# A cross-attention block: the turn of the row maxima with a stationary operand of 128 columns

## The diff under test

The buffer of the parts grows from 12 to 128 columns per query tile, all set to zero once in the opening; VectorE still writes the first 12. The turn's matmul takes all 128 columns as its stationary operand and so writes 128 partitions of `side`, of which ScalarE still reads 12.

```diff
--- before.py
+++ after.py
@@ -287,7 +287,7 @@
         v_sb = [sb(f"v_sb{s}", [P, KT, VW]) for s in range(2)]
         chunk_max = sb("chunk_max", [P, M_ROWS, NCH])
         neg_max = sb("neg_max", [P, QT, 4])
-        neg_parts = sb("neg_parts", [P, QT, PARTS, 4], BF16)
+        neg_parts = sb("neg_parts", [P, QT, P // 4, 4], BF16)
         shift_parts = sb("shift_parts", [PARTS * 4, LQ], BF16)
         ident_bf = sb("ident_bf", [P, P], BF16)
         probs = sb("probs", [P, 2, 4 * LQ])
@@ -989,6 +989,7 @@
 
             def prologue():
                 nc.vector.memset(inverse[:, :, :], 0.0)
+                nc.vector.memset(neg_parts[:, :, :, :], 0.0)
                 for stage in range(STAGES):
                     x_moments(0, stage)
                 for use in range(NCH + 1):
@@ -1100,7 +1101,7 @@
                     ins = nc.tensor.transpose(side[:, P * t:P * t + rows], place_of[0:rows, t, P * j:P * (j + 1)],
                                               ident[0:rows, 0:rows])
                 elif kind == "turn":
-                    ins = nc.tensor.matmul(side[0:4 * PARTS, P * i:P * (i + 1)],
+                    ins = nc.tensor.matmul(side[:, P * i:P * (i + 1)],
                                            neg_parts[:, i, :, :].rearrange("p a h -> p (a h)"), ident_bf[:, :],
                                            start=True, stop=True)
                 elif kind == "x":
```

## The computation

```python
qn = _layer_norm(Q, ln_q_g, ln_q_b)
q = (qn @ Wq + bq).reshape(B, Lq, H, DH).transpose(0, 2, 1, 3)
k = (KV @ Wk + bk).reshape(B, Lkv, H, DH).transpose(0, 2, 1, 3)
v = (KV @ Wv + bv).reshape(B, Lkv, H, DH).transpose(0, 2, 1, 3)
scores = jnp.einsum('bhqd,bhkd->bhqk', q, k) / jnp.sqrt(jnp.float32(DH))
attn = jax.nn.softmax(scores, axis=-1)
ctx = jnp.einsum('bhqk,bhkd->bhqd', attn, v)
x = Q + (ctx.transpose(0, 2, 1, 3).reshape(B, Lq, D) @ Wo + bo)
h = _layer_norm(x, ln_ff_g, ln_ff_b)
return x + (jax.nn.silu(h @ W1 + b1) @ W2 + b2)
```

## Baseline

| what | before |
|---|---|
| median of three runs | 3663.59 us |
| profiled execution: its own time / its span | 3659.6 / 3657.8 us |
| mean granted clock of TensorE | 0.992 |
| busy: TensorE, VectorE, ScalarE, GpSimd | 96%, 68%, 61%, 26% |
| chain that ended last: TensorE, VectorE, ScalarE | 81%, 12%, 3% |
| turn's matmuls: number, busy, mean of one | 256, 25.1 us, 221 ns |

### Its profile

How to read it: one execution, slowest core, us unless ns; L and a number is a source line. 1 busy time by engine, 2 the same in 40 slices (tenths; PEclk the granted TensorE clock), 3 DMA queues, 4 the chain that set the end, 5 groups by cost and what they waited for, 6 DMA issues and landing times.

```text
span 3657.8 us, 52477 instructions
## 1 busy us (share of the span) xinstructions
PE 3495.7 (96%) x19620; PEld 1552.4 (42%) x19620; DVE 2474.9 (68%) x4580; ACT 2243.8 (61%) x2979; POOL 950.3 (26%) x1340
## 2 busy tenths in 40 slices
PE   6899999999999999999999999999999999999997
PEld 2333444444444444443444444444444444434434
DVE  6767667676676767667676676766767676676761
ACT  2566666666666665666656666566666656666564
POOL 5122223121231322323222241212313223132202
PEclk8999999999999999999999999999999999999999
DMA  4223212132221222212232121321213222122200
GB/s 97 60 40 63 40 33 46 34 66 42 36 49 32 59 42 52 41 30 52 42 66 40 29 48 35 66 43 33 50 32 61 43 44 49 30 53 42 43 7 12
DMA packets 121535, 162.96 MB, mean 45 GB/s; under 512 B 37040, under 2 KB 102592, under 8 KB 118208
## 3 DMA queue, kind: packets, MB, share of 16 engines
q1 hardware_dynamic: 120896, 159.40, 22.2%
q10 hardware_dynamic: 384, 0.20, 0.0%
HBM read 46.43 MB, written 8.39 MB: 15 GB/s over the span
## 4 chain that ended last, share of the span: by engine, by line
PE 81%; DVE 12%; ACT 3%; issue 2%; DMA 1%; SPq 0%; POOL 0%; ACTq 0%; DVEq 0%
PE o_ps L1197 20%; PE rows_ps L1163 19%; PE scores L1178 14%; DVE chunk_max L974 8%; PE side L1131 6%; PE side L1128 6%; PE side L1117 5%; PE side L1109 5%; ACT probs L821 2%; PE side L1113 1%; PE side L1121 1%; DVE stats L852 1%; DVE resid L879 1%; PE side L1100 1%; ACT ctxT L738 1%
## 5 line engine op out<-in xcount | busy, mean ns | idle before, releaser
L974 DVE TENSOR_REDUCE chunk_max<-rows_ps 128x1 f32<-128x512 f32 (+1 forms) x3328 | 2117.2, 666 | 1049.8 <-PE rows_ps L1163 1041.5
L821 ACT ACTIVATE probs<-scores 128x1024 f32<-128x1024 f32 (+1 forms) x1664 | 1676.9, 1024 | 1135.3 <-PE scores L1178 1128.3
L1163 PE MATMUL rows_ps<-k_stack,q_stack 96*128 96x512 bf16 (+1 forms) x4096 | 1215.7, 338 | 83.9 <-DVE chunk_max L974 52.4
L1178 PE MATMUL scores<-q_stack,k_stack 99*128 99x512 bf16 (+1 forms) x3328 | 1036.5, 379 | 7.2 <-DMA q_stack<-shift_parts 4.2
L1197 PE MATMUL o_ps<-probs,v_sb 128*32 128x512 f32 x6656 | 886.3, 605 | 0.4 <-ACT probs L821 0.4
L1163 PEld LDWEIGHTS rows_ps<-k_stack,q_stack 96*128 96x128 bf16 x4096 | 332.0, 97 | 1169.9 <-DVE chunk_max L974 960.9
L1178 PEld LDWEIGHTS scores<-q_stack,k_stack 99*128 99x128 bf16 (+1 forms) x3328 | 324.8, 100 | 303.7 <-issue 42.0
L585 POOL TENSOR_TENSOR rest<-whole,k_parts 128x512 f32<-128x512 f32 x124 | 117.1, 944 | 962.8 <-ACT k_parts L766 928.3
L1128 PE MATMUL side<-hT,w_sb 128*128 128x256 f32 x968 | 258.6, 379 | 0.0
L1197 PEld LDWEIGHTS o_ps<-probs,v_sb 128*32 128x32 f32 x6656 | 130.8, 108 | 294.3 <-issue 220.4
L1131 PE MATMUL side<-w_sb,ffT 128*128 128x256 f32 x960 | 244.9, 381 | 0.6
(11 more groups left out here) (126 smaller groups left out, 2054.0 us busy)
## 6 DMA issues: line engine op xcount, KB each, us to landing
k_stack<-k_parts SPq DMA_DIRECT2D x768, 50.0 KB, 2.2
k_stack<-k_stack SPq DMA_DIRECT2D x192, 200.1 KB, 5.6
ctx_nat<-in_ctx SPq DMA_DIRECT2D x47, 512.0 KB, 4.0
q_stack<-q_stack SPq DMA_DIRECT2D x192, 64.0 KB, 3.4
q_stack<-q_parts SPq DMA_DIRECT2D x756, 16.0 KB, 1.8
x_nat<-in_x SPq DMA_DIRECT2D x16, 512.0 KB, 6.1
resid<-in_x SPq DMA_DIRECT2D x32, 256.0 KB, 2.7
out<-resid SPq DMA_DIRECT2D x32, 256.0 KB, 2.5
```

What stands on the lines that cost most here:

```text
L821: nc.scalar.activation(probs[0:rows, (q + t) % 2, 2 * LQ * pair:2 * LQ * (pair + 1)], scores[0:rows, 2 * LQ * pair:2 * LQ * (pair + 1)], A ...
L974: nc.vector.tensor_reduce(dst, src, AX.X, ALU.max).then_inc(rows_read, 1)
L1163: last = nc.tensor.matmul(rows_ps[:, m % 2, d0:d0 + w], q_stack[s][0:STACK, h, P * t:P * (t + 1)], k_stack[s][0:STACK, h, k0:k0 + w], star ...
L1178: ins = nc.tensor.matmul(scores[0:keys_in(t), LQ * j:LQ * (j + 1)], k_stack[s][:, h, P * t:P * t + keys_in(t)], q_stack[s][:, h, :], start ...
```

## Timing with the edit

About level: a run takes 0.29% less time than it did.

| | before | after |
|---|---|---|
| median | 3664.46 us (8 runs, 3660.82 to 3665.12) | 3653.86 us (8 runs, 3651.15 to 3655.39) |
| ratio, 95% interval | | 0.9971 [0.996, 0.9982] |
| span of the profiled execution | 3657.8 us | 3652.7 us |

The kernel is 10.6 us faster, 0.29%. The prediction was 3656.0 us. The first lines of the page of after: span, busy times, and the engines' shares of the chain that ended last.

What follows compares the result with a forecast made beforehand. TensorE was taken as the bound, busy 96% of the span. Full gains in 32 turns and half gains in 32 summed to 9.6 us, cut to 7.6 us, giving 3656.0 us, between 3651 and 3662.

Steps and rivals of the forecast that it cites:

- The cause: At the turn among full-width matmuls: the change of column width keeps the next weights from loading under the running matmul.
- The gain of one turn: TensorE, matmul ahead to scores: 0.64 us to 0.46, nearly 0.2 us; waiting turns, way out only: 0.32 to 0.24, about 0.1.
- The count of turns: About half of the 64 turns come straight from the queue, the rest wait for VectorE or ScalarE: 32 and 32.
- the prediction's sum of 9.6 us: TensorE time saved over all turns: 32 x 0.2 + 32 x 0.1 = 9.6 us.
- The discount of a fifth: After the turn TensorE again waits for VectorE's row maxima, so only four fifths of the gain is kept, 7.6 us.
- The rival: Turn's gaps unrelated to width stay; wider loads cost at most 2.6 us, giving 3666 us; no chance of its own.

## Review

### Why the prediction was right, and where its terms were off

**The cause.** The kernel became 10.6 us faster (3664.46 to 3653.86 us, ratio 0.9971 [0.996, 0.9982]) because a matmul whose stationary operand (the one loaded as weights) has 12 columns, standing among matmuls of full width, costs TensorE a gap on both sides. The turn (four matmuls with an identity that turn the row maxima, done 64 times) was such a case: its weights were loaded only 0.31 us after the start of the matmul ahead, and those of the scores behind it only 0.32 us after the turn's first matmul. With 128 columns these loads start 0.04 and 0.17 us after the same matmuls (at the turn of 1731.40 us; the first load came within 0.07 us in every turn that had no wait ahead). Before, the turn itself started 0.31 us after the matmul ahead of it, and the scores 0.32 us after the turn's first matmul; with 128 columns both gaps are 0.22 us.

This was forecast, and is shown: with the enlarged and zeroed buffer kept but only 12 of its columns taken, the kernel took 3663.52 us with the gaps of before; with 64 columns it took 3666.05 us, the ratio to the kernel before being 1.0001 [0.9992, 1.001], and the gaps stayed; with 65 it took 3654.13 us, gaps 0.22 and 0.23 us. And with 12 columns but the turn moved directly ahead of the product with the values, whose operands have 32 columns, a turn added 0.18 us instead of 0.42.

In the Trainium skill, TensorEngine Tiling (Array Packing), section Tiling Modes, states under Key Properties: "Changing tiling mode (not just tile) drains the TensorE". The modes that this page of the Trainium skill lists have 128, 64 or 32 columns. The traces agree: the step lies between 64 and 65 columns, and from 12 columns to 32 there is no such gap (the values start 0.12 us after the turn's first matmul).

**The gain of one turn** was forecast about right: nearly 0.2 us for a turn with no wait ahead (0.64 us from the matmul ahead to the scores went down to 0.44), and about 0.1 us where TensorE stood waiting for VectorE (0.32 us from the turn to the scores went down to 0.24).

**The count of turns was too low.** The prediction took half of the 64 turns for waiting ones, from the idle time that the weight loads showed in front of them. In fact 47 turns had the gap of 0.31 us on the way in, and besides the first and the last of all only the 15 that wait for VectorE's residual sum really stood still. The 14 others whose load is put down to ScalarE only looked like waiting. One of them before (idle time of the weight load in brackets):

```profile
1792.16 0.38 PE L1163 MATMUL rows_ps<-k_stack,q_stack 96*128 96x512 bf16 x1
...
1792.47 0.20 PEld L1103 LDWEIGHTS side<-ident_bf,neg_parts 128*12 128x12 bf16 x4 [0.43 <-ACT tanh_sb L714]
1792.47 0.39 PE L1103 MATMUL side<-ident_bf,neg_parts 128*12 128x128 bf16 x4
...
1792.79 0.39 PE L1178 MATMUL scores<-q_stack,k_stack 99*128 99x512 bf16 x1
```

and after:

```profile
1792.00 0.38 PE L1164 MATMUL rows_ps<-k_stack,q_stack 96*128 96x512 bf16 x1
1792.07 0.36 PEld L1104 LDWEIGHTS side<-ident_bf,neg_parts 128*128 128x128 bf16 x4 [0.19 <-ACT tanh_sb L714]
...
1792.21 0.39 PE L1104 MATMUL side<-ident_bf,neg_parts 128*128 128x128 bf16 x4
...
1792.44 0.38 PE L1179 MATMUL scores<-q_stack,k_stack 99*128 99x512 bf16 x1
```

The load's 0.43 us of idle time carry the name of ScalarE's tanh, but the matmul row shows no wait: the gap behind the matmul of 1792.16 set the start, the same 0.31 us as in turns that waited for nobody. With the wide operand the load waits 0.19 us for ScalarE, and at 1792.07, 0.07 us after the start of the matmul ahead, still comes in time. On average the two gaps of the 47 turns went from 0.631 to 0.443 us and the one gap of the 15 from 0.321 to 0.234 us, so 47 turns gained 0.19 us and 15 gained 0.09 us: 8.8 + 1.3 = 10.1 us, as much as sixteen batches at 0.63 us make. That the prediction's sum of 9.6 us came so near is in part luck: it took 32 full gains instead of 47, but also 32 half gains instead of 15, and both gains a little too large.

**The discount of a fifth was the step that missed.** It supposed that TensorE would lose part of its lead waiting for VectorE's row maxima, and brought the sum down to 7.6 us (four fifths of 9.6 are 7.7). Those waits went only from 52.4 to 54.9 us over the whole kernel, and a batch of four turns kept about 0.63 us in the trace, where its gaps alone make 3 x 0.188 + 0.087 = 0.65 us. Without the discount the sum was 9.6 us, and 10.6 us were measured.

**The rival**, that the gaps have nothing to do with the width and wider loads add 2.6 us, fell: the gaps shrank from 0.31 and 0.32 to 0.22 us with the width, and the loads did grow from 87 to 97 ns, but they now start under the matmul ahead.

### What to carry to other kernels

Look for matmuls with few stationary columns between wide ones: if such a matmul, or the one behind it, starts later than its neighbours do (here 0.31 against 0.22 us), widening the operand past 64 columns with zeros removed both gaps here, and moving it directly ahead of other narrow ones (12 columns ahead of 32) removed the gap behind it. Columns that nobody reads cost nothing here, as the weight load hides under the matmul ahead. A wait named in front of a weight load is not yet a stall of the array: compare it with the matmul's own row.

### What the runs showed of the hardware beyond what was expected

Widening from 12 to 64 columns was worth nothing (3666.05 us), one column more nearly the whole gain (3654.13 us, against 3653.86 us with 128 columns). Where the narrow turn was moved directly ahead of the product with the values, its matmuls of 12 columns and the following ones of 32 columns overlapped: the first of the values started 0.05 us before the turn's last matmul (1844.38 against 1844.43 us), while four wide or four narrow ones of the turn start about 0.06 us apart.
